# A graph layer in fp32 halves: the merged tile is turned on VectorE in 32x32 blocks, and a chunk's layers, merge and norm run one to two groups earlier

## The diff under test

The four TensorE transposes of a chunk's merged tile are replaced by 16 VectorE transposes, each over 4 blocks of 32x32 (one block of every 128-column tile). They read and write SBUF, and x is then added from SBUF and not from PSUM. The first layer stands at step 1 (was 2), the merge at step 7 (was 9). ScalarE and VectorE take the accumulators at groups 2 and 4 (were 3 and 5), the layers from group 5 (was 6), the merged tile at 11 (was 12); VectorE turns at 12, adds x and takes the row statistics at 13 as before, and normalises at 15 as before; the square root on ScalarE is at 14 (was 15). In the last chunk the norm of the chunk before is no longer split, part in the loop of groups and part behind it.

```diff
--- before.py
+++ after.py
@@ -37,7 +37,11 @@
 FIRST_LAGS = [0] * 13 + [1, 2, 3]
 LAST_LAGS = [3] * 12 + [4, 5, 6, 6]
 BY_SLOT = 4
-NORM_STEP = 13
+QUAD = 32
+LAYER_STEP = 1
+MERGE_STEP = LAYER_STEP + 2 * LAYERS
+TAKE_STEP = LAYER_STEP + 4
+TURN_STEP = TAKE_STEP + 2 * LAYERS + 1
 EARLY = (4, 2, 0)
 WARM = 8
 
@@ -103,6 +107,7 @@
         resid_lo = sb("resid_lo", [P, COLS], F32R)
         merged_sb = sb("merged_sb", [P, COLS])
         y = sb("y", [P, COLS])
+        turned_sb = sb("turned_sb", [P, COLS])
         normed = sb("normed", [P, COLS])
         zeros = sb("zeros", [P, COLS], F32R)
         ident = sb("ident", [P, P])
@@ -172,7 +177,7 @@
         rows_half_done = [sem(f"rows_half_done{half}") for half in range(2)]
         merge_done = sem("merge_done")
         merged_ready = sem("merged_ready")
-        rows_done = sem("rows_done")
+        turned_ready = sem("turned_ready")
 
         y_ready = sem("y_ready")
         stats_ready = sem("stats_ready")
@@ -350,13 +355,6 @@
                 if b == 1:
                     last.then_inc(merge_done, 1)
 
-            def turn(m):
-                pe.wait_ge(merged_ready, m + 1)
-                for j in range(TILES):
-                    last = nc.tensor.transpose(turned[:, j * P:(j + 1) * P], merged_sb[:, j * P:(j + 1) * P],
-                                               ident[:, :])
-                last.then_inc(rows_done, 1)
-
             def rows_residual(half):
 
                 cols = columns(half)
@@ -385,13 +383,11 @@
 
             def mlp_step(m, s):
 
-                if 2 <= s < 2 + 2 * LAYERS:
-                    layer((s - 2) % 2, m, (s - 2) // 2)
-                if s == 9:
+                if LAYER_STEP <= s < LAYER_STEP + 2 * LAYERS:
+                    layer((s - LAYER_STEP) % 2, m, (s - LAYER_STEP) // 2)
+                if s == MERGE_STEP:
                     merge(0, m)
                     merge(1, m)
-                if s == 11:
-                    turn(m)
 
             def chunk(c, m, lags, after=lambda left: None):
                 behind = 0
@@ -426,13 +422,12 @@
             keep_warm(spare, WARM)
             chunk(0, None, FIRST_LAGS)
             pe.wait_ge(w_lo_ready, 1)
-            pe.wait_ge(ident_ready, 1)
             pe.wait_ge(resid_lo_ready, 1)
             pe.wait_ge(ident_r_ready, 1)
             with pe.Fori(1, LAST) as c:
                 chunk(c, c - 1, LAGS)
             chunk(LAST, LAST - 1, LAST_LAGS, early_layers)
-            pe.wait_ge(y_ready, LAST)
+            pe.wait_ge(merged_ready, LAST)
             for half in range(2):
                 rows_residual(half)
             for half in range(2):
@@ -527,15 +522,15 @@
 
             def mlp_step(m, g):
 
-                if g == 3:
+                if g == TAKE_STEP - 3:
                     take_acc(0, m)
-                if g == 5:
+                if g == TAKE_STEP - 1:
                     take_acc(1, m)
-                if 6 <= g < 6 + 2 * LAYERS:
-                    take_layer((g - 6) % 2, m, (g - 6) // 2)
-                if g == 12:
+                if TAKE_STEP <= g < TAKE_STEP + 2 * LAYERS:
+                    take_layer((g - TAKE_STEP) % 2, m, (g - TAKE_STEP) // 2)
+                if g == TAKE_STEP + 2 * LAYERS:
                     take_merged(m)
-                if g == NORM_STEP + 2:
+                if g == TURN_STEP + 2:
                     deviation(m)
 
             for k in range(2):
@@ -561,11 +556,9 @@
                     mlp_step(c - 1, g)
             for g in range(GROUPS):
                 a_high(LAST, g)
-                if g < NORM_STEP:
-                    mlp_step(LAST - 1, g)
+                mlp_step(LAST - 1, g)
             take_acc(0, LAST)
             take_layer(0, LAST, 0)
-            deviation(LAST - 1)
             take_layer(0, LAST, 1)
             for half in range(2):
                 take_acc_half(half)
@@ -615,9 +608,21 @@
                 high_h(b, m, n)
                 low_h(b, m, n)
 
+            def blocks(tile, quadrant, k):
+
+                return tile[quadrant * QUAD:(quadrant + 1) * QUAD, :].rearrange(
+                    "p (t k a) -> p t k a", t=TILES, k=P // QUAD)[:, :, k, :]
+
+            def turn(m):
+
+                dve.wait_ge(merged_ready, m + 1)
+                for d in range(P // QUAD):
+                    for r in range(P // QUAD):
+                        nc.vector.transpose(blocks(turned_sb, r, d), blocks(merged_sb, d, r)).then_inc(turned_ready, 1)
+
             def residual(m):
-                dve.wait_ge(rows_done, m + 1)
-                nc.vector.tensor_tensor(y[:, :], turned[:, :], x1_sb[:, bass.ds(m * COLS, COLS)],
+                dve.wait_ge(turned_ready, (m + 1) * (P // QUAD) ** 2)
+                nc.vector.tensor_tensor(y[:, :], turned_sb[:, :], x1_sb[:, bass.ds(m * COLS, COLS)],
                                         ALU.add).then_inc(y_ready, 1)
 
             def statistics(j, rows):
@@ -680,12 +685,14 @@
             def norm_step(m, step):
 
                 if step == 0:
+                    turn(m)
+                elif step == 1:
                     residual(m)
                     dve.wait_ge(y_ready, m + 1)
                     for j in range(TILES):
                         statistics(j, y)
                     dve.wait_ge(stats_ready, (m + 1) * TILES)
-                elif step == 1:
+                elif step == 2:
                     for j in range(TILES):
                         variance(j)
                 else:
@@ -697,14 +704,14 @@
 
             def mlp_step(m, g):
 
-                if g == 3:
+                if g == TAKE_STEP - 3:
                     split_h(0, m, 0)
-                if g == 5:
+                if g == TAKE_STEP - 1:
                     split_h(1, m, 0)
-                if 6 <= g < 6 + 2 * LAYERS:
-                    split_h((g - 6) % 2, m, (g - 6) // 2 + 1)
-                if g >= NORM_STEP:
-                    norm_step(m, g - NORM_STEP)
+                if TAKE_STEP <= g < TAKE_STEP + 2 * LAYERS:
+                    split_h((g - TAKE_STEP) % 2, m, (g - TAKE_STEP) // 2 + 1)
+                if g >= TURN_STEP:
+                    norm_step(m, g - TURN_STEP)
 
             first_x_high()
             x_low(0, 0)
@@ -729,13 +736,9 @@
 
             for g in range(GROUPS):
                 a_low(LAST, g)
-                if g < NORM_STEP:
-                    mlp_step(LAST - 1, g)
+                mlp_step(LAST - 1, g)
             split_h(0, LAST, 0)
-            norm_step(LAST - 1, 0)
-            norm_step(LAST - 1, 1)
             split_h(0, LAST, 1)
-            norm_step(LAST - 1, 2)
             split_h(0, LAST, 2)
             take_last_layer()
             for l in range(LAYERS):
```

## The program it belongs to

```python
# x, x2: 4096x128; adj: 4096x4096; W1, W2: 3x128x128; Wm: 128x256
def conv(x, a, eps, W, b):
    ax = a @ x
    h = ax + (1.0 + eps[0]) * ax
    for i in range(3):
        h = relu(h @ W[i].T + b[i])
    return h
merged = concatenate((conv(x, adj, eps1, W1, b1), conv(x2, adj, eps2, W2, b2)), axis=1)
out = layernorm(x + merged @ Wm.T + bm, axis=-1)
```

## Baseline

| what | value |
|---|---|
| time, median of 3 | 411.02 us (410.94 to 411.33) |
| the profiled execution | 411.39 us, its span 409.7 us |
| TensorE busy (matmuls) | 401.8 us, 98% |
| VectorE busy | 257.3 us, 63% |
| ScalarE busy | 202.2 us, 49% |
| waits of TensorE named by the profile | 1.4 us and 0.8 us, both at the start |
| chain that ended last | TensorE 96% |
| granted TensorE clock | 0.997 |

### Profiler output for the unedited kernel

The page is one execution under the profiler, slowest core; times in us unless marked ns, Lnnn a source line. Parts: engine busy times, 40 slices in busy tenths (PEclk is TensorE's granted clock), DMA queues, the critical chain, the costliest instruction groups (busy, mean ns, idle before and its releaser), DMA issues.

```text
span 409.7 us, 5182 instructions
## 1 busy us (share of the span) xinstructions
PE 401.8 (98%) x1781; PEld 331.4 (81%) x1781; DVE 257.3 (63%) x410; ACT 202.2 (49%) x247; POOL 15.0 (4%) x24
## 2 busy tenths in 40 slices
PE   7999999999999999999999999999999999999994
PEld 5888888888888888888888888888888888888883
DVE  3988776368563876619666296644866368663364
ACT  4875654456444554446443464435654355344122
POOL 1005300000000000000000000000000000000000
PEclk9999999999999999999999999999999999999998
DMA  7998685238543485435844268441864438641000
GB/s 268 392 412 317 213 282 176 104 117 315 160 156 105 164 294 174 154 102 175 288 132 154 95 224 262 154 154 51 289 206 156 142 100 289 201 154 51 2 26 26
DMA packets 23033, 74.12 MB, mean 181 GB/s; under 512 B 2608, under 2 KB 4016, under 8 KB 23024
## 3 DMA queue, kind: packets, MB, share of 16 engines
q1 hardware_dynamic: 21744, 71.51, 51.3%
q0 software_dynamic: 560, 1.84, 1.2%
q10 hardware_dynamic: 720, 0.66, 0.5%
HBM read 71.90 MB, written 2.10 MB: 181 GB/s over the span
## 4 chain that ended last, share of the span: by engine, by line
PE 96%; DMA 2%; DVE 1%; ACTq 0%; ACT 0%; issue 0%; DVEq 0%
PE acc L317 27%; PE acc L316 27%; PE acc L315 27%; PE mlp L343 2%; PE mlp L342 2%; PE mlp L341 2%; DMA x_in<-x 2%; PE merged L343 1%; PE merged L342 1%; PE merged L341 1%; PE turned L356 1%; PE acc L328 1%; PE acc L331 1%; PE acc L335 1%; PE spare L370 0%; ACTq L210 0%
## 5 line engine op out<-in xcount | busy, mean ns | idle before, releaser
L315 PE MATMUL acc<-a_hi,x_hi 128*128 128x512 f32 x496 | 193.6, 390 | 0.0
L317 PE MATMUL acc<-a_lo,x_hi 128*128 128x512 f32 x496 | 193.1, 389 | 0.0
L316 PE MATMUL acc<-a_hi,x_lo 128*128 128x512 f32 x496 | 193.0, 389 | 0.0
L602 DVE TENSOR_TENSOR a_lo<-a_in,a_hi 128x1024 fp32r<-128x1024 f32 x124 | 151.7, 1237 | 57.1 <-ACT a_hi L463 55.6
L463 ACT CAST a_hi<-a_in 128x1024 fp32r<-128x1024 f32 x124 | 128.0, 1049 | 30.6 <-DMA a_in<-adj_t 29.4
L317 PEld LDWEIGHTS acc<-a_lo,x_hi 128*128 128x128 f32 x496 | 93.1, 188 | 19.4
L316 PEld LDWEIGHTS acc<-a_hi,x_lo 128*128 128x128 f32 x496 | 93.1, 188 | 19.2
L315 PEld LDWEIGHTS acc<-a_hi,x_hi 128*128 128x128 f32 x496 | 93.1, 188 | 19.1
L483 ACT ACTIVATE h<-mlp,params_sb 128x512 f32<-128x512 f32 x44 | 30.4, 691 | 87.6 <-PE mlp L343 87.6
L607 DVE CAST h_hi<-h 128x512 fp32r<-128x512 f32 x59 | 25.1, 426 | 59.9 <-ACT h L483 52.9
L611 DVE TENSOR_TENSOR h_lo<-h,h_hi 128x512 fp32r<-128x512 f32 x59 | 40.9, 693 | 2.0
(11 more groups left out here) (78 smaller groups left out, 169.1 us busy)
## 6 DMA issues: line engine op xcount, KB each, us to landing
a_in<-adj_t SPq DMA_DIRECT2D x124, 512.0 KB, 4.0
a_in<-adj_t SPq DMA_DIRECT2D x8, 256.0 KB, 5.8
out<-normed POOLq DMA_DIRECT2D x7, 256.0 KB, 3.9
x_sb<-x SPq DMA_DIRECT2D x6, 256.0 KB, 5.9
x_in<-x SPq DMA_DIRECT2D x6, 256.0 KB, 5.7
w_in<-wts SPq DMA_DIRECT2D x1, 512.0 KB, 6.9
x_sb<-x ACTq DMA_DIRECT2D x2, 128.0 KB, 4.6
x_in<-x ACTq DMA_DIRECT2D x2, 128.0 KB, 5.3
```

Source lines behind the costliest of these rows:

```text
L315: nc.tensor.matmul(acc[b][:, :], xh, ah, start=(t == 0), stop=False)
L316: nc.tensor.matmul(acc[b][:, :], xl, ah, start=False, stop=False)
L317: last = nc.tensor.matmul(acc[b][:, :], xh, al, start=False, stop=(t == T - 1))
L602: nc.vector.tensor_tensor(a_lo[:, s, :], a_in[:, g % LOADS, :], a_hi[:, s, :].bitcast(F32), ALU.subtract).then_inc(a_lo_ready, 1)
```

## On the chip

Run time stayed within half a per cent, down by 0.45%.

The changed kernel takes 409.16 us (median of 6, 408.79 to 409.74) against 411.08 us (410.82 to 411.52): a ratio of 0.9955, 95% interval 0.9945 to 0.9965, or 1.9 us less (1.4 to 2.3).

A forecast was written before the change was run, and what follows sets the result against it. The prediction took TensorE to bound the kernel: seven turns leaving it save 3.2 us, and the added VectorE work, 25 us, stays off the path, giving 407.8 us with a range of 407.2 to 409.3 us.

The forecast's parts named there:

- the mechanism: TensorE, busy for 98% of the span, bounds the kernel; whatever leaves its stream shortens the end if nothing new makes it wait.
- the price of what leaves: A turn on TensorE costs 0.45 us, seven turns 3.1 us, and 3.2 us with the next few late starts.
- The forecast direction: The whole kernel faster by over 0.2%: chance 0.86; within 0.2%: 0.06; slower by over 0.2%: 0.08.
- the condition that nothing new makes TensorE wait: The new VectorE work, 25 us in all, stays off the path while the low halves of adj stay ahead.
- the time that TensorE gives to the chain on ScalarE and VectorE: From the merge at step 7 to step 14: 16.3 us, of which other ScalarE and VectorE work takes 10.1 us.
- a VectorE transpose was put at 0.22 us: On VectorE, 16 small transposes per chunk at 0.22 us each, estimated at 3.5 us per turn.
- 0.39 us per transpose: Before step 14, 6.2 us are left for the turn, or 0.39 us for each transpose.
- the tightest place: Step 14, where TensorE wants groups 14 and 15, 16.3 us behind the merge at step 7.
- it brings nothing to take the norm out of VectorE's work behind the groups of the last chunk: In the last chunk the norm leaves VectorE's tail, which brings nothing because TensorE never waited for it.

## Looking back

### Why the prediction was right, and where a step of it missed

Right in the mechanism and in the price of what leaves: the kernel was bound by TensorE, the four transposes of the merged tile were forecast to cost it about 0.46 us per chunk, and 0.48 us came off each chunk of the loop, 49.44 to 48.96 us. That the gain is this, and not the earlier order, is shown by a kernel with the earlier order and the turn still on TensorE: 410.8 us, and 49.44 us a chunk. The forecast direction held. The measured 409.16 us lies in the range of 407.2 to 409.3 us, near its upper end, and that is partly luck: the forecast of 407.8 us left out a wait of 1.70 us, and the range reached only 1.5 us above it.

The step that missed is the condition that nothing new makes TensorE wait, and in it two terms. First, the time that TensorE gives to the chain on ScalarE and VectorE between the merge and the low half of group 15, the chunk's last group of adj, was taken as six steps of 12 matmuls, 16.3 us, for all seven chunks. That holds in the loop. In the last chunk the schedule leaves out the second accumulator's groups at steps 12 and 13, so TensorE asks for the low half of group 15 after 13.6 us. Second, a VectorE transpose was put at 0.22 us, from four row statistics of 128 elements that take 0.87 us (the end of the last one is counted in; their starts stand about 0.2 us apart), and follows its neighbour by 0.33 us, so that a turn takes 5.3 and not 3.5 us. With 5.3 us the chain ends 15.1 us behind the merge. With 3.5 us it would have ended at about 13.3 us (an estimate: 15.1 less 1.8), just in time even in the last chunk. The main cause of the measured outcome is therefore: seven turns of 0.48 us leave TensorE, 3.4 us, and one wait of 1.70 us in the last chunk gives half of that back.

Both terms are shown. With half of the transposes left out the wait was gone and the kernel took 407.4 us. With all of them, but one 1.36 us group of the last chunk put back ahead of the place, the wait fell from 1.70 to 0.34 us and the kernel took 408.2 us. With the addition of x, the statistics and the square root of the last chunk moved behind the groups it was gone as well, at 407.9 us.

Right, too, was the forecast that TensorE would wait in every chunk only from 0.39 us per transpose on: in the loop 1.1 us were left before step 14, which is 0.07 us on each of 16 transposes of 0.33 us. A kernel with 24 transposes in a turn used this up, and each chunk of the loop became 1.78 us longer (422.65 us in one execution). But the forecast named step 14 as the tightest place, and with 24 transposes 1.5 us of this stood at step 12: the two are about equally tight. What the prediction did not say is how much hangs on the earlier order: with the VectorE turn in the old order TensorE waited 2.1 us in each of six chunks and 3 us in the tail, and the kernel took 427 us. The order is worth nothing alone, and without it the turn on VectorE is a loss.

The forecast that it brings nothing to take the norm out of VectorE's work behind the groups of the last chunk was true, but not all of it: by moving it among the groups, the change put it into the chain that TensorE then waited for.

### What to carry to other kernels

Work that is moved to an idle engine is free only while the chain that it joins ends before its data is asked for; reckon that for each place in the schedule, and above all for a first or last part that is peeled off with an order of its own, not from the engine's busy share. Price a moved instruction by the distance between two starts of the same instruction in a row, with a reserve, because a neighbour of the same size may overlap where it does not. And when a move in time looks worthless by itself, ask what it makes room for before it is judged.

### What the runs showed of the hardware that was not expected

The transposes of VectorE stand in a row without overlap here, and the row statistics, of about the same length, overlap. The chain of the changed kernel in the turn, start, us and what:

```profile
372.13 0.30 DVE turned_sb L621
372.43 0.03 issue
372.46 0.30 DVE turned_sb L621
372.76 0.03 issue
```

A transpose takes 302 ns and the next begins 31 ns behind its end, 0.33 us from start to start. A row statistic of 128 elements takes 281 ns in the mean, and four of them take 0.87 us, so that one follows the other by about 0.2 us, ahead of the end of the one before. Each of these transposes writes to another 32 partitions than the one before it, and the statistics do not; whether the gap comes from that or from the transpose itself, no run here shows.

The Trainium skill, in "VectorE: DVE Perf Modes", section "The TRN2 errata — SBUF-src ops pay a fixed extra latency per instruction", says that an operation with its source in SBUF pays a fixed extra cost per instruction, so that many small tiles pay it once per tile, and has (N+151)/0.96 ns for an fp32 tensor_tensor. The traces agree for the low halves, 1224 ns by that formula of the Trainium skill and 1219 ns as median; carried over to a transpose of 128 elements the formula gives an estimate of 291 ns, and 302 was measured.

TensorE's clock after a wait was not the same each time: in the kernel with the turn in the old order, one of six waits of equal length (2.2 us from start to start) was followed by 0.51 of the full clock for 3.5 us, while the windows behind the five others, and behind the one of 3.2 us in the tail, show 1.00; the single wait of the changed kernel was followed by matmuls at the usual 0.23 us. What tells them apart stays open.
